# Mamba-2 blocks and a mixture of experts on one core: routing steps reordered, a remainder kept in PSUM, one product walked in another order

## The edit

1. Dense batch 0: the mix for it (`weigh_picks`, `split_mix`) is made ahead of the wait for the ranks, PE waits for 23 routing steps and not 33, the first weighed input (`weigh_x(0)`) stands ahead of `places(0)`, and `owners(0)` behind the first dense product. ACT copies the turned mix ahead of the last root and the table load. PE does the gate of batch 1 behind the first expert's products. The routing steps of batch 1 move back by one dense expert.
2. Dense batch 1: the second group of gathered rows is weighed and added behind the last dense product; the first group three experts later.
3. `split_cum`: the remainder stays in the other part of the PSUM bank of `cum`, not in an SBUF tile; the bank is released after the last of the three parts, with one more wait.
4. `h_of`: for blocks along bands the product is walked with the bands innermost, not the times.

```diff
@@ tensor
             def mix_turned(b, o):
-                pe.wait_ge(s_mix, MIX_STEPS * (b + 1))
+                pe.wait_ge(s_mix, (23, 2 * MIX_STEPS)[b])
...
             first_hidden(0)
-            second_gate()
             first_mix()
...
             second_hidden(0)
             spread_mix(2)
+            second_gate()
             for k in range(1, E - 1, 2):
@@ scalar
             early_root(2)
-            last_root()
-            act.preload_act_table_set("silu_and_others")
             act.wait_ge(s_m0, 1)
             act.activation(cum_t[0][0:NPART * QUAD, :], bank[1].bitcast(BF16)[0:NPART * QUAD, 0:DCK], ACT.Copy
                            ).then_inc(s_gc, 1)
+            last_root()
+            act.preload_act_table_set("silu_and_others")
...
-                    if k == 6:
+                    if k == 5:
                         second_rows(1)
@@ vector
-                dve.tensor_tensor(h_chunk(n, c), x_chunk(n, c), in_chunk(n, rstd[:, c, :]), ALU.mult).then_inc(s_h, 1)
+                if kind(n) == 0:
+                    ap = h_chunk(n, c), x_chunk(n, c), in_chunk(n, rstd[:, c, :])
+                else:
+                    ap = (t.rearrange("p a v t -> p t a v") for t in (
+                        h_chunk(n, c), x_chunk(n, c), in_chunk(n, rstd[:, c, :])))
+                o, x, r = ap
+                dve.tensor_tensor(o, x, r, ALU.mult).then_inc(s_h, 1)
...
-                o = filled("cum", n, 0)[:, 0:P].rearrange("p (i a h) -> p i a h", a=2, h=HEADS)
+                o, r4 = (filled("cum", n, 0)[:, P * half:P * (half + 1)].rearrange("p (i a h) -> p i a h", a=2, h=HEADS)
+                         for half in range(2))
...
-                r4 = rest[:].rearrange("p (i a h) -> p i a h", a=2, h=HEADS)
                 dve.tensor_copy(part(0), o).then_inc(s_hi, 1)
                 dve.wait_ge(s_hi, n + 1)
-                dve.tensor_tensor(r4, o, part(0), ALU.subtract).then_inc(s_read[turn["cum", n, 0][0]], 1)
-                q, count = turn["cum", n, 0]
-                dve.wait_ge(s_read[q], count + 1)
+                dve.tensor_tensor(r4, o, part(0), ALU.subtract).then_inc(s_rest, 1)
+                dve.wait_ge(s_rest, n + 1)
                 dve.tensor_copy(part(1), r4).then_inc(s_mid, 1)
                 dve.wait_ge(s_mid, n + 1)
                 dve.tensor_tensor(part(2), r4, part(1), ALU.subtract).then_inc(s_lo, 1)
+                dve.wait_ge(s_lo, n + 1)
+                dve.nop().then_inc(s_read[turn["cum", n, 0][0]], 1)
...
             share_picks(0)
+            weigh_picks(0)
+            split_mix()
...
             tiles_held(rank_bank)
             with_bases(rank_bank)
             dve.nop().then_inc(s_read[turn["rank", LAST, 0][0]], 1)
+            weigh_x(0)
             places(0)
-            owners(0)
-            weigh_picks(0)
-            split_mix()
-            weigh_x(0)
             weigh_x(1)
             for k in range(E):
                 if k and k + 1 < E:
                     weigh_x(k + 1)
                 dense_hidden(k)
                 if k == 0:
+                    owners(0)
+                if k == 1:
                     second_logits()
...
-                for at, b, g in ((1, 0, 0), (3, 0, 1), (5, 0, 2), (8, 1, 0), (12, 1, 1)):
+                for at, b, g in ((1, 0, 0), (3, 0, 1), (5, 0, 2), (11, 1, 0)):
                     if k == E + at:
                         weigh_rows(b, g)
                     if k == E + at + 1:
                         add_rows(b, g)
+            weigh_rows(1, 1)
+            add_rows(1, 1)
             add_sum(1)
             weigh_rows(1, 2)
             add_rows(1, 2)
```

More of the change, by code:

```diff
@@ L233, in build @@
         dta = sb("dta", [P, P])
-        rest = sb("rest", [P, P])
         parts = [sb(f"parts{s}", [P, NPAIR, HALF], BF16) for s in range(2)]
@@ L2221, in _ @@
                 if k == 0:
+                    owners(0)
+                if k == 1:
                     second_logits()
-                if k == 1:
+                if k == 2:
                     largest()
-                if k == 2:
+                if k == 3:
                     without_largest()
-                if k == 3:
+                if k == 4:
                     second_largest()
-                if k == 4:
+                if k == 5:
                     first_of_second()
-                if k == 5:
                     join_picks()
```

## The computation

```python
def mamba2(x, ...):                       # 12 times: 6 layers, along time (t), then along bands (b)
    zxbcdt = x @ Win; z, xBC, dt = ...    # causal convolution of 4 taps and silu over xBC
    h = dA_t * h + xdt_t * B_t            # scan over the sequence, 8 heads
    y = y + D * xh
    return rmsnorm(y * silu(z), gnorm) @ Wout

for i in range(6):                        # x: (2 batches, 128 times, 16 bands, 64)
    xt = xt + mamba2(rmsnorm(xt, t_norm[i]), ...)     # sequences of 128 times
    xb = xb + mamba2(rmsnorm(xb, b_norm[i]), ...)     # sequences of 16 bands

t = _ln_t(x)                              # then 16 experts, the two best of each token
probs = softmax(t @ gate_w + gate_b); top_probs, top_idx = top_k(probs, 2)
hidden = silu(t @ w1[e]) * (t @ w2[e]); out = x + sum_e dispatch_e * (hidden @ w3[e])
```

## The kernel as it stood

| what | before |
| --- | --- |
| time, median of 3 (range) | 1107.07 us (1106.78 to 1108.38) |
| the profiled execution, and its span | 1107.33 us, 1105.6 us |
| busy over the span: PE, DVE, ACT, POOL | 87%, 78%, 70%, 34% |
| chain that ended last: PE, issue, POOL, DVE | 37%, 35%, 15%, 7% |
| 500 to 900 us: PE busy, DVE busy | 355.63 of 400, 337.57 of 400 |
| 960 to 1000 us: PE busy, DVE busy | 37.78 of 40, 29.83 of 40 |
| PE, gate of batch 1 (L911, two halves) | 1.08 us each, from 949.36 and from 950.77 |
| PE, first product of the second dense expert (L1260) | starts at 959.90 |
| PE, the first unit's rows turned (L1306) | starts at 995.41 |
| PE waits, 100 to 900 us, for DVE h_b (L1833), em (L1928) | PE 3.3 and 0.4; weight loads 4.6 and 24.1 us |

### Profiler output for the unedited kernel

How to read it: one execution, slowest core, us unless ns; L and a number is a source line. 1 busy time by engine, 2 the same in 40 slices (tenths; PEclk the granted TensorE clock), 3 DMA queues, 4 the chain that set the end, 5 groups by cost and what they waited for, 6 DMA issues and landing times.

```text
span 1105.6 us, 47657 instructions
## 1 busy us (share of the span) xinstructions
PE 960.0 (87%) x20374; PEld 564.6 (51%) x20374; DVE 867.8 (78%) x1362; ACT 769.0 (70%) x1496; POOL 376.0 (34%) x415
## 2 busy tenths in 40 slices
PE   4789888899888988889888888988898889799995
PEld 2455444554454544455545445554455445458863
DVE  5689787887977887889888878978698877775364
ACT  3777776887678777777877787777778766333331
POOL 8621141242231411421413223223223224475375
PEclk9899999999999999999999999999999999699997
DMA  3403101100111101011001011011011002155631
GB/s 76 148 17 98 33 16 33 44 17 15 23 34 33 37 3 33 17 36 41 17 14 33 23 34 37 3 34 34 16 41 37 14 15 79 55 142 156 173 71 39
DMA packets 111755, 50.36 MB, mean 46 GB/s; under 512 B 85753, under 2 KB 104505, under 8 KB 111545
## 3 DMA queue, kind: packets, MB, share of 16 engines
q1 hardware_dynamic: 98072, 41.54, 14.5%
q0 software_dynamic: 3072, 3.15, 1.1%
q10 hardware_dynamic: 10400, 2.62, 1.0%
HBM read 24.66 MB, written 10.49 MB: 32 GB/s over the span
## 4 chain that ended last, share of the span: by engine, by line
PE 37%; issue 35%; POOL 15%; DVE 7%; ACT 5%; DMA 1%; POOLq 0%; ACTq 0%; DVEq 0%
PE ring L1027 8%; POOL ysq L596 6%; PE ybank L1122 5%; PE ring L1061 4%; PE ring L1047 4%; PE oss L1134 3%; POOL xs L657 2%; POOL zs L657 2%; PE ring L1079 2%; PE oss L1137 2%; DVE em L1928 2%; DVE yt L1935 1%; ACT xs L1510 1%; DVE yg L1948 1%; PE ring L1306 1%
## 5 line engine op out<-in xcount | busy, mean ns | idle before, releaser
L1928 DVE TENSOR_TENSOR em<-em,gs 128x1536 f32<-128x1536 f32 (+1 forms) x192 | 300.8, 1586 | 11.4 <-ACT em L1491 10.8
L1491 ACT ACTIVATE em<-ring 128x512 f32<-128x512 f32 x480 | 248.9, 598 | 22.7 <-PE ring L1102 18.5
L596 POOL TENSOR_TENSOR ysq<-yg 128x512 f32<-128x512 f32 x96 | 110.8, 1154 | 276.7 <-DVE yg L1948 276.7
L1122 PE MATMUL ybank<-em,xdt 64*32 64x64 f32 (+1 forms) x12288 | 180.9, 237 | 26.8 <-issue 25.6
L1122 PEld LDWEIGHTS ybank<-em,xdt 64*32 64x32 f32 x12288 | 150.6, 105 | 89.3 <-issue 59.4
L1102 PE MATMUL ring<-rt,lt 128*64 128x512 bf16 x960 | 146.7, 394 | 20.1 <-ACT em L1491 12.4
L1956 DVE TENSOR_TENSOR on<-oss,rr 128x256 f32<-128x256 f32 x96 | 40.5, 422 | 80.2 <-ACT rr L1501 75.4
L603 POOL TENSOR_TENSOR x_b<-on,x_b 128x256 f32<-128x256 f32 x48 | 35.0, 730 | 195.7 <-DVE on L1956 195.7
L603 POOL TENSOR_TENSOR x_t<-on,x_b 128x256 f32<-128x256 f32 x48 | 41.8, 870 | 175.5 <-DVE on L1956 175.4
L1935 DVE SCALAR_TENSOR_TENSOR yt<-xs,col,ybank 128x256 f32<-128x256 f32 x192 | 83.0, 472 | 21.7 <-PE ybank L1122 21.7
L1102 PEld LDWEIGHTS ring<-rt,lt 128*64 128x64 bf16 x960 | 44.6, 109 | 104.8 <-issue 40.7
(11 more groups left out here) (310 smaller groups left out, 1821.8 us busy)
## 6 DMA issues: line engine op xcount, KB each, us to landing
x_b<-x_t SPq DMA_DIRECT2D x48, 128.0 KB
rt<-wcat SPq DMA_DIRECT2D x64, 96.0 KB, 2.0
cm<-bc SPq DMA_DIRECT2D x24, 224.0 KB, 2.6
rt<-lt SPq DMA_DIRECT2D x120, 24.0 KB
sorted_y<-yt ACTq DMA_DIRECT2D x10, 256.0 KB, 3.0
sorted_x<-h_b SPq DMA_DIRECT2D x4, 512.0 KB, 4.5
cw<-in_L_conv_t_cw SPq DMA_DIRECT2D x6, 320.0 KB
cw<-in_L_conv_b_cw SPq DMA_DIRECT2D x6, 320.0 KB, 3.2
```

The lines of the kernel that those rows point to most:

```text
L596: pool.tensor_tensor(out=ysq[c % 2][:], in0=yg[c % 2][:], in1=yg[c % 2][:], op=ALU.mult).then_inc(s_ysq, 1)
L1122: mm = pe.matmul(ybank[QUAD * q:QUAD * (q + 1), ab, to:to + hi - lo], xdt[m % 2][rows, 8 * (i % 2) + 4 * first + q, r, :], em[rows, p % EM ...
L1491: emptied(act.activation(em[:, p % EM_SLOTS, :, HALF * j:HALF * (j + 1)], o.rearrange("p (h t) -> p h t", h=HEADS), ACT.Exp), "seg", n, i, ...
L1928: dve.tensor_tensor(e, e, gs[n % 2][:, i:i + 1, 0:wide].to_broadcast([P, HEADS, wide]), ALU.mult).then_inc(s_w, 1)
```

## A guess before measuring

The prediction took GpSimd's 48 gathers, started after batch 0's last store, to set the end. It summed 1107.1 less 4 (tail) and 1.5 (walk) to 1101.5 us, range 1096 to 1106.

## Timing with the edit

Change in run time: -0.43%.

| what | before | after |
| --- | --- | --- |
| time, median of 17 (range) | 1108.45 us (1104.36 to 1115.1) | 1104.9 us (1101.28 to 1107.51) |
| ratio after to before, 95% interval | | 0.9957 (0.9943 to 0.9971) |
| profiled execution, and its span | 1107.33 us, 1105.6 us | 1107.51 us, 1105.8 us |
| DVE busy over the span | 867.8 us | 851.3 us |
| logits of batch 0 (the blocks are done) | 939.43 us | 943.51 us |

The changed kernel is 0.4% faster by the recorded ratio (the plain quotient of the two medians is 0.9968, which is 3.5 us), and 1104.9 us lies in the range given. The before time is now taken from 17 executions and not 3, and its median has moved from 1107.07 to 1108.45 us.

A forecast was written before the change was run, and what follows sets the result against it.

The forecast's parts named there:

- The path: Tail: 48 GpSimd gathers after batch 0's last store set the end; bringing batch 0's units forward brings it forward equally.
- The size of the tail's gain: Dense batch 0: mix and first weighed input made earlier, the input by 5.5 us; about 4 us reach units and gathers.
- the gate of batch 1: PE, dense batch 0: its 2.1 us now stand on PE's path; second expert starts near 955.7 instead of 959.9.
- all of this reaches the units, with PE nearly saturated: Second expert to units: PE is then nearly saturated, so about 4 us reach the units and the gathers.
- The blocks: Blocks: remainder from PSUM saves DVE 0.8 us a block; almost nothing reaches the path, as DVE waits for PE.
- the 1026 ns: Blocks: time of DVE's last remainder before, where its fastest took 293 ns; about 0.3 us expected from PSUM.
- The walk: Blocks along bands: product may fall from 1172 ns, or the stride just move to two reads; priced 1 to 2 us.
- The rival that I named: Blocks along bands: two strided reads cost 1 us more per product, 12 us lost, 1115 us; slower given 0.08.
- the hope of 692 ns: Blocks along bands: the new walk may bring the product from 1172 ns towards the time blocks' 692 ns.
- Gathered rows of batch 1: Dense batch 1: moving the second group's rows only frees PE and DVE and is off the chain to the end.

The follow-up runs named there:

- a few fillers: The changed kernel with 2 and 4 matmuls that nothing reads at two places in PE's waits; ratio 0.9982 (0.9959 to 1.0004) to the kernel before.

## Afterwards

### Why the prediction came out right, and where its terms were off

The main cause of the measured gain is the new order of DVE's steps ahead of dense batch 0, the part of the first batch's tokens that goes through all experts: the mix (its weights) is made before the ranks arrive, and the first weighed input before the places and the owners. With this alone the kernel was 0.21% faster (interval 0.02% to 0.40%), about 2.3 us; the whole change gave 0.43% (0.29% to 0.57%), and with the changed kernel measured again 0.25% (0.04% to 0.46%). The traces say it more sharply. From batch 0's first logits to the end it was 161.2 to 162.3 us in three profiles with the new order and 163.0 to 166.2 us in four with the old: 161.7 against 164.4 us on average. The slowest of the four is the one profile that the prediction had; without it the old order's average is 163.8 us, and the difference 2.1 us.

**The path.** I said that the end is set by 48 gathers on GpSimd, which start when batch 0's last output is stored, and that what brings batch 0's units (its scattered rows, run by expert) forward brings the end forward by as much. For this change that is right. From the first gather to the end it was 67.9 to 68.5 us in the kernels before and after and in all those with parts of the change. With places and owners put back ahead of the first weighed input, that input came 3.7 us later, the units 3.5 and the end 3.4 us later. It does not hold without a limit: when a few fillers in PE's waits brought the units 1.9 us further forward, PE waited 1.29 us at batch 1's first unit for its scattered rows, and at most 0.7 us reached the gathers.

**The size of the tail's gain.** I priced it at 4 us, from one profile of before; it is 2 to 3 us. This is the term that was mis-sized, in three steps.

First, the profile I counted from had a slower tail than is usual for that kernel: PE's granted clock had fallen to a mean of 0.84 in the ten microseconds from the logits on, where three other profiles with the same tail show 1.00, the ranks came 0.7 us later behind the logits (7.7 us against 7.0), and GpSimd's work beside DVE's steps cost 0.7 us more. Its second expert started 20.5 us behind the logits, the others' 19.1, and its clock was still 0.50 from 20 to 25 us, where theirs was 0.70 to 0.88, so its units started at 56.0 us and the others' at 52.6 to 53.4.

Second, I took the gate of batch 1 at the 2.1 us that it took while PE had nothing else to do. Moved behind PE's wait it ran at half clock and took 3.46 us. The first expert's product ahead of it took 1.22 us, where it takes 0.70 at full clock. So the first weighed input came earlier than forecast (12.0 us behind the logits, forecast 12.9), and the second expert later (17.3, forecast 16.3): 3.4 us was forecast from one to the other, and it was 5.3. Against 19.1 us the second expert started 1.8 us earlier, not 4.2.

Third, I took it that all of this reaches the units, with PE nearly saturated. They started at 51.7 to 51.8 us, 1.2 us ahead of the average of the three others: the clock came back no sooner than with the old order, so more dense products ran at half clock. The rest of the 2.1 us at the end comes from the stretch between units and gathers, 41.5 to 42.4 us against 42.3 to 43.0 (41.9 in the profile the forecast was made from), and whether it belongs to the change is open. With PE's waits filled with 16 matmuls that nothing reads, the clock stayed up, the gate took 1.87 us, and the stretch from the second expert to the units 32.6 us in place of 34.5.

**The blocks.** I said that the cheaper remainder saves DVE 0.8 us a block and almost nothing of time. Right on both: with the remainder in PSUM alone, DVE's last two steps of it fell by 19.7 us together (0.7 us a block in the last, 0.1 in the one before), and the kernel's time by 0.02%, within an interval of 0.19% faster to 0.15% slower. DVE was the second busiest engine there, at 84%, but PE was in its projections at that point and DVE waited for PE behind it. The cause of the 1026 ns was GpSimd's square running beside it, in 23 of 24 blocks: with the remainder in SBUF the same instruction takes 0.29 us while GpSimd is idle and 1.15 us while it multiplies, and with it in PSUM 0.29 us in all 24.

**The walk.** I gave 1 to 2 us for walking the product of the blocks along bands in another order. The product fell by 85 ns, and alone the walk measured 0.05% faster, within an interval of 0.13% slower to 0.22% faster. A walk along the bands trades a write with a stride for two reads with a stride. Measured by itself, the write's stride costs 0.48 us and the two reads' 0.54. The rival that I named, that reads with a stride cost much more than the write, does not hold; nor does the hope of 692 ns.

**Gathered rows of batch 1.** I called their move off the chain. That is right. Their new place frees DVE, which before waited up to 3.3 us for a gather in the middle of dense batch 1, but the last gather ends later than all of it: from first gather to end it was 68.2 us without the move and 68.1 and 67.9 with it.

**Right in sum.** 1101.5 us was forecast and 1104.9 measured, but the base has moved too: against the 1108.45 us of before in the same set, the gain is 0.43%, where 0.51% was forecast. That is nearer than the terms deserve, and partly luck: the tail was priced at 4 us and gave 2 to 3, the blocks at 1.5 us and gave nothing that can be told from zero. (The forecast's own sum, 1107.1 less 4 and 1.5, is 1101.6 and not 1101.5.) The part measured alone in the tail (2.3 us), and the blocks' (0.7 us, not distinct from nothing), make 3.0 us, and the interval of the whole begins at 3.2 us. The second measurement of the whole, 0.25%, is 2.8 us. What the first shows above the sum stays open; the intervals of single parts are some 2 us to either side. Open as well is whether the changed blocks cost a microsecond: their profiles end later on average than the two with the old blocks, yet the timed comparison shows 0.06% faster, within 0.16% slower and 0.27% faster.

**A better version.** With the gate put in PE's wait ahead of the first expert's second product, the tail took 160.8 us, the shortest seen, and the kernel was 0.42% (0.25% to 0.59%) faster than before. Against the change itself, timed beside it (0.25%, 0.04% to 0.46%), that is not clearly better, since the clock then fell during dense products (0.51 from 15 to 20 us behind the logits), and the scattered rows were the last to arrive: PE waited 1.0 us for them.

### What to carry to other kernels

Before pricing a move, look whether the one profile at hand is an ordinary one in the stretch that matters: a mark inside the kernel and two or three profiles told a 2 us gain from a 4 us one, where whole spans, which differ by some 7 us, could not. Look also what runs on a second path at the same pace: here the scatters were about half a microsecond from being the limit. Work that is moved from an idle time to the place behind it must be priced at the clock granted there. And an engine at 84% that is not the one waited for gives nothing back: 19.7 us of its time were saved for free and for nothing.

### What the runs showed of the hardware

- A VectorE subtraction with two SBUF inputs took up to four times as long while GpSimd computed from and to SBUF: 0.29 us alone and 1.15 us beside it (128x128, float32 and bfloat16 in, bfloat16 out). A cast of one such input took 0.23 and 0.95 us. With its float32 input in PSUM the subtraction took 0.29 us in all 24 blocks, 23 of them beside GpSimd's square.
- With GpSimd idle, a 128x512 float32 product took 0.69 us contiguous, 1.17 us with a write in steps of 76 bytes, 1.04 us with one read in steps of 256 bytes, 1.23 us with two, and 0.69 us with a write in runs of four elements.
- TensorE's waits ahead of the first expert's second product (1.07, 0.56 and 1.77 us in the changed kernel) were followed by a granted clock of 0.50 for several microseconds. With unread matmuls in the first and the last of them it was 1.00 all through. With unread matmuls in the first and the gate's in the last, PE was busy for as long (9.16 us of the first 10 and 4.44 of the next 5 in both), and it still fell to 0.50 behind them.
